# Edge blocks of eight columns in a two-layer graph network

**Trace summary.** One profiled execution on the slowest core, in us unless ns is written; L12 is line 12 of the kernel. 1 busy time (PEld: TensorE's weight loads), 2 busy tenths in 40 slices (PEclk: granted clock), 3 DMA queues, 4 the chain that ended last, 5 costly groups with the idle time before them and its releaser, 6 DMA issues. The chain is left out here.

```text
span 6030.7 us, 105229 instructions
## 1 busy us (share of the span) xinstructions
PE 5430.8 (90%) x32337; PEld 4364.1 (72%) x32337; DVE 2531.2 (42%) x5654; ACT 1962.1 (33%) x3111; POOL 4333.4 (72%) x4223
## 2 busy tenths in 40 slices
PE   5699999999999999999999999999759999999999
PEld 4477777777777777777777777777648888888876
DVE  5433333333333333333333333333467777777751
ACT  1122212221222122222222221222247777777751
POOL 3777777777777777777777777775547777777761
PEclk9555555555555555555555555555569999999985
DMA  3211111111111111111111111111111111111111
GB/s 89 47 39 39 39 39 38 39 39 38 39 39 39 38 39 39 38 39 39 39 39 39 39 38 39 38 39 26 39 30 22 22 22 22 22 22 22 22 26 33
DMA packets 281551, 216.11 MB, mean 36 GB/s; under 512 B 152959, under 2 KB 213404, under 8 KB 280986
## 3 DMA queue, kind: packets, MB, share of 16 engines
q0 software_dynamic: 134304, 137.82, 12.7%
q1 hardware_dynamic: 147193, 77.59, 4.8%
HBM read 200.56 MB, written 14.40 MB: 36 GB/s over the span
## 5 line engine op out<-in xcount | busy, mean ns | idle before, releaser
L735 POOL DMA_INDIRECT gat<-layer_rows,idx x4025 | 4106.0, 1020 | 1244.3 <-issue 1215.9
L1012 DVE TENSOR_TENSOR edge_buffers<-ps,gat 128x320 f32<-128x320 f32 x625 | 307.1, 491 | 2480.5 <-DMA gat<-layer_rows,idx 2164.5
L744 PE MATMUL ps<-w1e,edge_buffers 64*128 64x128 f32 (+1 forms) x3750 | 1128.7, 448 | 122.0 <-DVE edge_buffers L1012 107.1
L744 PEld LDWEIGHTS ps<-w1e,edge_buffers 64*128 64x128 f32 (+1 forms) x3750 | 897.8, 317 | 331.7 <-issue 204.8
L1570 ACT ACTIVATE node_buffers<-ps 125x800 bf16<-125x800 f32 x1152 | 954.2, 839 | 384.9 <-PE ps L1621 335.9
L774 PE MATMUL ps<-one_hots,edge_buffers 128*64 128x32 f32 x6250 | 792.8, 296 | 203.2 <-DVE cT L816 203.2
L774 PEld LDWEIGHTS ps<-one_hots,edge_buffers 128*64 128x64 f32 x6250 | 713.2, 222 | 281.7 <-issue 222.9
L971 ACT ACTIVATE edge_buffers<-ps,gcol 128x384 f32<-128x384 f32 x625 | 416.2, 666 | 1191.2 <-PE ps L753 1191.2
L1600 PE MATMUL ps<-edge_buffers,node_buffers 125*128 125x192 bf16 x7200 | 775.0, 248 | 0.0
L763 PE MATMUL ps<-w2d,edge_buffers 128*128 128x128 f32 x2500 | 763.6, 461 | 0.0
L763 PEld LDWEIGHTS ps<-w2d,edge_buffers 128*128 128x128 f32 x2500 | 579.5, 322 | 173.1 <-issue 173.1
(11 more groups left out here) (188 smaller groups left out, 3430.7 us busy)
## 6 DMA issues: line engine op xcount, KB each, us to landing
gat<-layer_rows,idx POOLq DMA_INDIRECT x4025
edge_buffers<-in_edge_pairs SPq DMA_DIRECT2D x625, 64.0 KB
edge_buffers<-in_edge_last SPq DMA_DIRECT2D x625, 16.0 KB
node_buffers<-in_x SPq DMA_DIRECT2D x5, 625.0 KB
layer_rows<-node_buffers SPq DMA_DIRECT2D x25, 125.0 KB
residual_rows<-node_buffers SPq DMA_DIRECT2D x5, 625.0 KB
layer_rows<-node_buffers SPq DMA_DIRECT2D x5, 625.0 KB
node_buffers<-residual_rows POOLq DMA_DIRECT2D x25, 125.0 KB, 4.7
```

Source lines behind the costliest of these rows:

```text
L735: pool.indirect_dma_start(out=gat[:, j, c, :], out_offset=None, in_=table[:, :], in_offset=bass.IndirectOffsetOnAxis(ap=idx[:, half, j, c: ...
L744: mm = pe.matmul(o[:, 2 * k * F:(2 * k + 1 + two) * F], ea[0:(1 + two) * ED, j, k * 128:(k + 1) * 128], w1e[0:(1 + two) * ED, 0:(1 + two) ...
```

**Starting point.**

| | before |
|---|---|
| median of 3 runs | 6038.45 us (6034.01 to 6039.39) |
| profiled execution: time, span | 6032.36 us, 6030.7 us |
| PE busy | 5430.8 us (90%) |
| PEld busy (weight loads) | 4364.1 us (72%) |
| DVE busy | 2531.2 us (42%) |
| ACT busy | 1962.1 us (33%) |
| POOL busy | 4333.4 us (72%) |
| gathers (L735) | 4025, busy 4106.0 us, 1215.9 us of issue before them |

**Reference program.**

```python
h = relu(layernorm(x))
m = concat([h[src], edge_attr_32]) @ W1 + b1            # layer 0
m = silu(layernorm(m, g1, be1))
m = silu(m @ W2 + b2)
agg = segment_sum(m, dst, N)
x = x + layernorm(silu(concat([agg, h]) @ Wu + bu), gn, bn)
h = relu(layernorm(x))                                  # layer 1
a = h + segment_sum(h[src], dst, N)
x = x + relu(a @ M1 + c1) @ M2 + c2
```

**Change tried.** A block has eight columns (391 blocks, the last padded), a round four blocks. One matmul forms the edge products of four columns, and one sums two columns by target: it yields two windows side by side, of which VectorE adds the even columns' part and then the odd columns'. Windows have 40 nodes; the one-hots are made by block and not by round. GpSimd waits for the add of the block two before, and no longer five before. The edge features come in one load per block. Layer 1 gathers three blocks for each pair of tiles, 108 in all.

```diff
-    UN = 5
-    WIN = 32
+    UN = 4
+    WIN = 40
+    GN = 3
...
-            for k in range(PAIRS):
-                two = 2 * k + 1 < BC
-                mm = pe.matmul(o[:, 2 * k * F:(2 * k + 1 + two) * F],
-                               ea[0:(1 + two) * ED, j, k * 128:(k + 1) * 128],
-                               w1e[0:(1 + two) * ED, 0:(1 + two) * F], start=True, stop=True)
+            for k in range(QUADS):
+                mm = pe.matmul(o[:, k * 4 * F:(k + 1) * 4 * F], ea[:, j, k, :], w1e[:, :], start=True, stop=True)
...
-            for c in range(BC):
-                mm = pe.matmul(to[0:F, 0:WIN], rows_of[:, c, :], oh[:, half, j, c, :],
-                               start=(c == 0), stop=(c == BC - 1))
+            for k in range(PAIRS):
+                mm = pe.matmul(to[:, 0:2 * WIN], rows_of[:, 2 * k:2 * k + 2, :].rearrange("p c f -> p (c f)"),
+                               oh[:, j, 2 * k:2 * k + 2, :].rearrange("p c w -> p (c w)"),
+                               start=(k == 0), stop=(k == PAIRS - 1))
...
-        NORMED, TURN, HID, SECOND, MSG, WSUM, WADD = 7, 9, 10, 11, 12, 14, 15
+        NORMED, TURN, HID, SECOND, MSG, HOT, WSUM, WADD = 6, 8, 9, 10, 11, 11, 13, 14
+        AHEAD = 2
...
-                        wait(pool, g_z, n - UN + 1)
+                        wait(pool, g_z, n - AHEAD + 1)
...
-                        add_sums(v, n, ag[(j - WADD) % 2]).then_inc(g_add, 1)
+                        of = ag[(j - WADD) % 2]
+                        to = window_of(v, n)
+                        add_even(v, to, of).then_inc(g_even, 1)
+                        wait(v, g_even, n + 1)
+                        add_odd(v, to, of).then_inc(g_add, 1)
...
-                    half, q = whole_round(e, j, 2)
-                    if in_rounds(q):
-                        wait(v, g_sum, (q - 1) * UN)
-                        one_hot_of_round(v, half, round_of(rel_all, q)).then_inc(g_oh, 1)
+                    s, n = lagged(e, j, HOT)
+                    if there(n):
+                        wait(v, g_sum, n + 1 - UN)
+                        one_hot(v, s, block_of(rel_all, n)).then_inc(g_oh, 1)
...
-        SUMS = ({5: 0, 12: 1}, {3: 2, 8: 3, 13: 4})
+        SUMS = ({8: 0}, {3: 1, 13: 2})
...
-                    wait(pool, k_sum, n - UN + 1)
+                    wait(pool, k_sum, n - GN + 1)
...
-BLOCK_COLUMNS = 5
+BLOCK_COLUMNS = 8
```

More of the change, by code:

```diff
@@ L21, in build_gnn @@
     X = mybir.AxisListType.X
-    XY = mybir.AxisListType.XY
     EPS = 1e-5
     N, F = x.shape
-    ED = edge_last.shape[1]
+    ED = W1.shape[0] - F
     BLOCKS, BC = src.shape[1], src.shape[2]
     EB = 128 * BC
-    UN = 5
-    ROUNDS = BLOCKS // UN
-    WIN = 32
+    UN = 4
+    ROUNDS = -(-BLOCKS // UN)
+    WIN = 40
     WINDOWS = -(-N // WIN)
@@ L40, in build_gnn @@
     BQ = CH // Q
-    PAIRS = -(-BC // 2)
-    E = BLOCKS * EB
-    COLS = E // 128
+    PAIRS = BC // 2
+    QUADS = BC // 4
+    COLS = dst_rows.shape[1] - 1
+    E = COLS * 128
     SLOTS = 64
@@ L56, in build_gnn @@
     GW = 128
-    assert EB == 5 * 128 and COLS == 125 * KC and (HEAD * KC) % HQ == 0 and COLS % CHUNKS == 0 and ITER * UN <= BLOCKS
-    assert CHUNKS == BQ == UN and NT <= 98 and TILES % 2 == 0 and 4 * T <= 512
-    assert BC % 2 == 1 and BLOCKS % UN == 0 and T % CH == 0 and CH % Q == 0 and F == 64 and ED == 32 and TP * Q <= 512
+    assert EB == 8 * 128 and COLS == 125 * KC and (HEAD * KC) % HQ == 0 and COLS % CHUNKS == 0 and ITER * GN <= BLOCKS
+    assert CHUNKS == BQ and GN < UN and NT <= 98 and TILES % 2 == 0 and 4 * T <= 512 and (BLOCKS - 1) * BC < COLS <= BLOCKS * BC
+    assert BC % 4 == 0 and T % CH == 0 and CH % Q == 0 and F == 64 and ED == 32 and TP * Q <= 512
     ctx = ExitStack()
@@ L117, in build_gnn @@
         w1n = sb("w1n", [128, F])
-        w1e = sb("w1e", [2 * ED, 2 * F])
+        w1e = sb("w1e", [4 * ED, 4 * F])
         b1r = sb("b1r", [1, F])
-        wmean = sb("wmean", [128, 4])
+        wmean = sb("wmean", [128, 6])
         w2d = sb("w2d", [128, 128])
@@ L126, in build_gnn @@
         c1col = sb("c1col", [128, HS])
-        rows = sb("rows", [1, 5, F])
-        b2rep = sb("b2rep", [3, BC, F], bf16)
-        ones_b = sb("ones_b", [3, 128], bf16)
+        row_room = sb("rows", [64, 5 * F])
+        rows = row_room[0:1, :].rearrange("o (k f) -> o k f", k=5)
+        b2rep = row_room[32:35, 0:BC * F // 2].bitcast(bf16).rearrange("k (c f) -> k c f", c=BC)
+        ones_b = row_room[32:35, BC * F // 2:].bitcast(bf16)
         gb = sb("gb", [128, 3, F])
@@ L141, in build_gnn @@
         gat = sb("gat", [128, UN, BC, F])
-        one_hots = sb("one_hots", [128, UN * BC * F])
-        oh = one_hots[:, 0:2 * UN * BC * WIN].rearrange("p (h j c w) -> p h j c w", h=2, j=UN, c=BC)
+        one_hots = sb("one_hots", [128, 1564])
+        oh = one_hots[:, 0:UN * BC * WIN].rearrange("p (j c w) -> p j c w", j=UN, c=BC)
         st = sb("st", [128, 3, UN * BC])
@@ L169, in build_gnn @@
         again(XB)
-        zn = view([128, UN, 2 * PAIRS, F])
+        zn = view([128, UN, BC, F])
         sq = view([128, UN, BC, F])
@@ L198, in build_gnn @@
         hoh = view([125, 2, HQ // 2, NT, 2], bf16)
-        view, again = region("edge_buffers", max(3 * F * T * 2, 38400))
+        view, again = region("edge_buffers", max(3 * F * T * 2, 3 * 4 * BLOCKS * BC + 1024))
         dst_all = view([128, BLOCKS, BC], i32)
@@ L206, in build_gnn @@
         b2left = view([1, 2, F])
-        again(2 * COLS * 4)
+        again(2 * BLOCKS * BC * 4)
         head_k = view([125, KC], i32)
@@ L216, in build_gnn @@
         again()
-        ea = view([2 * ED, UN, PAIRS * 128])
+        ea = view([4 * ED, UN, QUADS, 128])
         zb = view([128, 2, UN, BC, F])
@@ L332, in build_gnn @@
         s_b1 = sem("b1_repeated")
-        WL = 16 * 20
+        WL = 16 * 22
         KEYS = 7
@@ L349, in _ @@
                     sp.dma_start(w2d[k * F:(k + 1) * F, k * F:(k + 1) * F], W2).then_inc(s_w, 16)
+                for k in range(4):
                     sp.dma_start(w1e[k * ED:(k + 1) * ED, k * F:(k + 1) * F], W1[F:F + ED, :]).then_inc(s_w, 16)
@@ L483, in weights @@
                     v.wait_ge(s_w, WL)
-                    for k, (lo, w) in enumerate(((F, w1n[F:2 * F, :]), (0, w1e[0:ED, 0:F]), (ED, w1e[ED:2 * ED, F:2 * F]),
-                                                 (0, b1r[:, :]))):
+                    for k, (lo, w) in enumerate(((F, w1n[F:2 * F, :]), (0, b1r[:, :]))
+                                              + tuple((i * ED, w1e[i * ED:(i + 1) * ED, i * F:(i + 1) * F]) for i in range(4))):
                         m = wmean[lo:lo + w.shape[0], k:k + 1]
@@ L491, in weights @@
                         v.tensor_scalar(w, w, m, None, ALU.subtract).then_inc(s_dstep, 1)
-                    v.wait_ge(s_dstep, 12)
+                    v.wait_ge(s_dstep, 18)
                     v.tensor_copy(b1q[:, :, :], per_tile(b1r[:, :], Q)).then_inc(s_b1, 1)
@@ L516, in ordered, with columns_of @@
                     v.wait_ge(s_test, 2)
+                def columns_of(t):
+                    return t.rearrange("p n c -> p (n c)")[:, 0:COLS]
                 def offsets():
@@ L664, in _ @@
                 pe.wait_ge(s_const, 15)
-                pe.wait_ge(s_dstep, 12)
+                pe.wait_ge(s_dstep, 18)
                 pe.wait_ge(s_b1, 1)
@@ L761, in second_products, with window_sums, one_hot @@
                       start=True, stop=False, skip_group_check=True)
-            for k in range(BC // 2):
+            for k in range(PAIRS):
                 mm = pe.matmul(o[:, k * 128:(k + 1) * 128], hT[:, j, k * 128:(k + 1) * 128], w2d[:, :],
                                start=False, stop=(k == PAIRS - 1), skip_group_check=True)
[L765 to L768, removed]
-            return mm
-        def window_sums(pe, half, j, rows_of, to):
-            for c in range(BC):
-                mm = pe.matmul(to[0:F, 0:WIN], rows_of[:, c, :], oh[:, half, j, c, :],
-                               start=(c == 0), stop=(c == BC - 1))
-            return mm
[L778 to L785, removed]
+            return mm
+        def window_sums(pe, j, rows_of, to):
+            for k in range(PAIRS):
+                mm = pe.matmul(to[:, 0:2 * WIN], rows_of[:, 2 * k:2 * k + 2, :].rearrange("p c f -> p (c f)"),
+                               oh[:, j, 2 * k:2 * k + 2, :].rearrange("p c w -> p (c w)"),
+                               start=(k == 0), stop=(k == PAIRS - 1))
+            return mm
+        def one_hot(v, j, rel):
+            return v.tensor_tensor(oh[:, j, :, :], per_tile(winf[:, :], BC), bcast(rel, WIN), ALU.is_equal)
         def block_of(t, n):
@@ L791, in load_edges @@
         def load_edges(sp, n, j, done):
[L793 to L796, removed]
+            of = edge_quads[n, :, :] if isinstance(n, int) else edge_quads[bass.ds(n, 1), :, :].rearrange("o k e -> (o k) e")
+            sp.dma_start(ea[:, j, :, :].rearrange("k q e -> k (q e)"), of).then_inc(done, 16)
```

(116 more changed lines are left out.)

24 lines of the change are left out of this document (9 added, 15 removed).

**Forecast.** The prediction took GpSimd's issuing of gathers to bound the kernel in both layers. It summed 6038 + 4 - 45 + 8 = 6005 us and predicted 6003 us, range 5945 to 6060 (faster 0.68, same 0.13, slower 0.19).

**Outcome.** Faster: a run takes 1.7% less time than it did.

The kernel after takes 5935.67 us (median of 8 runs, 5929.44 to 5945.71) against 6036.97 us before: a ratio of 0.9833, 95% interval 0.9822 to 0.9844. That is 101 us less, where 6003 us with 5945 to 6060 was predicted.

A forecast was written before the change was run, and what follows sets the result against it.

The forecast's parts named there:

- The bound: Both layers: GpSimd's issuing of gathers sets the pace, 1.27 us each in layer 0; TensorE second, its relief no gain there.
- Layer 1: Layer 1's gathers: 864 in place of 900, 36 fewer at 1.24 us each, so -45 us.
- the delay per one-hot in layer 0: Layer 0, VectorE's one-hot per block: 0.2 us of gather delay each, 78 us against some 75 before, no change.
- The drain: The drain of layer 0 holds larger blocks: about +8 us, a guess.
- The strongest way to slower: Each block's one-hot delays a gather by its whole 0.49 us, 192 us not 75: about 6120 us; slower had 0.19.
- The lead of two blocks: GpSimd's wait for the add two blocks before: 20 us of gathers ahead, so no new wait expected.

**Why the prediction was wrong.**

Of the 99 us between the profiled executions before and after, 53 came from the gathers of layer 0, 46 from those of layer 1 and 7 from the drain behind layer 0; the other stages took 7 us more. The prediction (6003 us; its terms add up to 6005) had +4 for 3 more gathers in layer 0, nothing for one-hots, -45 for layer 1 and +8 for the drain. Its miss is in layer 0.

An undisturbed gather takes 0.94 us on GpSimd, with 0.30 us before the next one. What a gather takes beyond 0.94 us is called stretching here, and the gather is said to be held. A one-hot is the comparison by which VectorE builds the matrices for the sums by target.

**The bound was right.** The prediction said that GpSimd's gathers set the pace in both layers, and that TensorE's lighter work gives nothing. In the kernel after, GpSimd is without a pause in layer 0 (1513.6 us busy and 486.2 us of issue in 2000 us). With layer 0's window sums made twice, the gathers of layer 0 took 3925 us against 3922, and only the drain behind them grew by more. With all of TensorE's old work but one-hots by block, they took 3913 us.

**Layer 1 was right in size, but by two errors.** Counted were 36 fewer gathers at 1.24 us, 45 us; measured were 46 us. The price left out the stretching, as if VectorE's work caused a fixed total of it. Leaving out 36 gathers of layer 1 and nothing else took 57.5 us off, so at least the whole 1.50 us of a gather goes with it. The timeline tells why: from 4600 to 5600 us of the kernel before, 422 gathers started at least 0.1 us ahead of the end of a running comparison of VectorE and took 1.34 us on the mean, 244 did not and took 0.94 us. One of the first sort (start, length, instruction):

```profile
4600.69 0.98 DVE L1676 TENSOR_TENSOR node_buffers<-ioh,node_buffers 128x1600 bf16<-128x1600 bf16 x1
4601.29 1.20 POOL L735 DMA_INDIRECT gat<-layer_rows,idx  x1 [0.30 <-issue]
```

The hold is met by each gather, so fewer gathers meet it less often. In the kernel after 469 of 662 started so (71% in place of 63%), which gave back a part.

**The step that failed is the delay per one-hot in layer 0.** The prediction saw that a one-hot of 0.98 us held one gather of each round by 0.6 us, and set 0.2 us per block for the shorter ones, a figure that it gave no row for: 78 us, no change. Measured over layer 0, the stretching of gathers that started in a one-hot fell from 71 to 7 us, 0.02 us per block. All stretching there fell from 73 to 16 us (of the 16, 9 are of gathers that started in VectorE's normalisation); these 57 us are the main cause of the miss. It is a matter of the moment, and of what is left: if a one-hot is running when a gather starts, the gather ends 0.82 us behind the one-hot's end, or takes its usual 0.94 us if that is later. With the same rule for the normalisation this fits each of the 2908 gathers of the kernel before from 400 to 4100 us to 0.02 us. So the last 0.12 us of a one-hot cost nothing, and one that starts behind the gather's start doesn't hold it. Before, every round's one-hot ran across a gather's start with 0.58 to 0.91 us left (116 held gathers from 400 to 4100 us). After, three of four start 0 to 0.15 us behind a gather's start and are over, at 0.5 us, long before the next one 1.25 us later (23 were held, by 0.3 us each).

Four runs show that this is the cause. One-hots by block in the kernel before, and nothing else of the change, took layer 0's gathers from 3975 to 3913 us. The long one-hot of the kernel before, only moved to 0.1 to 0.6 us behind a gather's start, took them to 3905 us. Where a smaller move left it 0.05 to 0.11 us ahead of the start in 10 rounds of 118, those 10 gathers took 1.70 us or more, and the others 0.94 us. And in the kernel after, one-hots put 0.4 us later changed nothing (3922 us), as they still began and ended between two starts.

The Trainium skill (GPSIMD Engine Reference, Key points) says that GpSimd shares its SBUF interfaces with VectorE, with contention for VectorE instructions with two SBUF inputs. The trace agrees: the one-hot compares two SBUF inputs, and held gathers by up to 0.8 us. VectorE's other work in layer 0 fits too. In the kernel before, 232 gathers started while its sum of squares (one input) ran and 47 while it added the edge products out of PSUM to the gathered rows (one SBUF input), and all took 0.94 to 0.96 us; the normalisation, with two SBUF inputs, held gathers of the kernel after to as much as 1.41 us. No run here shows which port it is.

**The drain** was guessed at 8 us more; it took 6.7 us less. Blocks are larger, but TensorE has less to do there; no run tells the two apart. The drain is the one part of layer 0 where its load was seen to count: in the profile with the sums made twice it took 24 us more.

**The strongest way to slower**, each one-hot holding a gather for its whole length, had the right mechanism and the wrong moment. The lead of two blocks cost 3.7 us of 2000, close to the nothing that was expected.

**What to carry to other kernels.**

Where GpSimd issues gathers back to back, as here, the time is the number of gathers times the cost of one, and the cost of one hangs on what VectorE runs at the moment when it starts. Look in the timeline at which VectorE instruction runs across the start of a stretched gather, and how much of it is left then. Moving it by some 0.6 us, to just behind a gather's start, was worth as much here (69 us of layer 0's 3975) as cutting it into short ones (62 us). A lighter engine that isn't the bound shows in its busy share (TensorE from 90% to 73% here) and not in the time.

**What was not expected of the hardware.**

The hold has a sharp edge. In the kernel before with its one-hot moved by the smaller step, of the gathers that started within 0.11 us after the one-hot, those at 0.05 us or more took 1.70 us or more, and those at 0.04 us or less took 0.94 us. In the kernel after the edge lies at the same 0.04 us.

From layer 1's last gather to the end, the profiles of before and after took 201 to 202 us; the granted clock fell to 0.50 (1.2 GHz) some 20 us into this final stage and stayed there. In one execution of the kernel with the one-hots put later it ran at 1.00 (2.4 GHz) and took 118.6 us, with the same instructions. A stretch of it there, then one of the kernel after (busy time by stretch):

```profile
5760.00:5790.00 30.00, 30.00 (x161) 19.84 (x160) 5.97 (x16) 10.84 (x16) 10.70 (x9) 1.00 0.46 81
```

```profile
5800.00:5840.00 40.00, 40.00 (x114) 26.07 (x114) 4.62 (x12) 6.77 (x10) 6.60 (x5) 0.50 0.19 35
```

TensorE had been busy at 1.00 in layer 1 before it in both. Two of 19 executions of the kernel before were also 80 to 90 us shorter (5945 and 5955 us) at a higher mean clock; neither was profiled. What decides it stays open, and 84 us hang on it.
